# Token loads one block further ahead on GpSimd, and two deviations of the norms ahead of the first key evacuations on ScalarE

**Profiler page.** One profiled execution on the slowest core, in us unless ns is written; L12 is line 12 of the kernel. 1 busy time (PEld: TensorE's weight loads), 2 busy tenths in 40 slices (PEclk: granted clock), 3 DMA queues, 4 the chain that ended last, 5 costly groups with the idle time before them and its releaser, 6 DMA issues.

```text
span 973.3 us, 19546 instructions
## 1 busy us (share of the span) xinstructions
PE 824.5 (85%) x7246; PEld 685.7 (70%) x7246; DVE 744.1 (76%) x1812; ACT 578.3 (59%) x1476; POOL 132.1 (14%) x199
## 2 busy tenths in 40 slices
PE   6899998967976649999898158999999988789997
PEld 5688886545555539999898125887777876677886
DVE  4689887697487587887665565888888878899896
ACT  4688884554264236776664127888888876044434
POOL 0000001032032032443223101111111110000000
PEclk9999999979899559999889669999999987799999
DMA  7233320210100165666650402111111030000001
GB/s 270 67 99 99 100 78 1 78 54 1 65 2 2 55 243 198 220 223 213 238 195 23 151 0 108 45 45 45 30 38 45 23 131 1 0 1 1 1 1 44
DMA packets 28829, 78.66 MB, mean 81 GB/s; under 512 B 5624, under 2 KB 10752, under 8 KB 24256
## 3 DMA queue, kind: packets, MB, share of 16 engines
q1 hardware_dynamic: 26528, 71.39, 21.4%
q0 software_dynamic: 2208, 6.03, 1.8%
HBM read 61.81 MB, written 13.50 MB: 77 GB/s over the span
## 4 chain that ended last, share of the span: by engine, by line
PE 64%; DVE 17%; ACT 9%; issue 5%; DMA 3%; POOL 1%; SPq 1%; ACTq 0%; DVEq 0%; POOLq 0%
PE ps L649 28%; PE ps L679 7%; PE ps L1020 6%; PE ps L685 6%; PE ps L628 4%; PE ps L693 3%; ACT e L1309 2%; PE ps L839 2%; DMA xs<-moe_in,source 2%; PE ps L638 1%; DVE self_max L1839 1%; DVE stat L1615 1%; ACT kts L1243 1%; PE ps L1119 1%; DVE mx L1764 1%
## 5 line engine op out<-in xcount | busy, mean ns | idle before, releaser
L1309 ACT ACTIVATE e<-ps,mx 128x256 f32<-128x256 f32 x256 | 120.2, 488 | 22.8 <-DVE mx L1764 22.4
L1764 DVE TENSOR_REDUCE mx<-ps 128x4 f32<-128x1024 f32 x64 | 78.2, 1223 | 32.4 <-PE ps L679 32.2
L679 PE MATMUL ps<-kts,QM 32*128 32x256 f32 x768 | 89.9, 401 | 6.0 <-DVE mx L1716 3.2
L649 PE MATMUL ps<-ctx_hi,kv_hi 128*128 128x256 f32 x192 | 59.9, 312 | 20.8 <-DMA ctx_lo<-ctx_parts 13.6
L2081 DVE TENSOR_TENSOR w_lo<-big_a,w_hi 128x1024 fp32r<-128x1024 f32 x60 | 72.0, 1221 | 1.3 <-ACT w_hi L1454 1.2
L1454 ACT ACTIVATE w_hi<-big_a 128x1024 fp32r<-128x1024 f32 x60 | 62.1, 1057 | 18.3 <-PE ps L1020 17.4
L649 PE MATMUL ps<-xb_hi,w_hi 128*128 128x256 f32 (+1 forms) x240 | 70.1, 292 | 3.0 <-DVE xb_lo L2063 1.5
L679 PEld LDWEIGHTS ps<-kts,QM 32*128 32x128 f32 x768 | 54.8, 184 | 24.3 <-issue 17.2
L649 PE MATMUL ps<-xb_hi,w_lo 128*128 128x256 f32 (+1 forms) x240 | 69.4, 289 | 0.0
L649 PE MATMUL ps<-xb_lo,w_hi 128*128 128x256 f32 (+1 forms) x240 | 69.4, 289 | 0.0
L1265 ACT ACTIVATE p<-p,mx 128x256 f32<-128x256 f32 x128 | 63.4, 501 | 2.5 <-DVE mx L1716 2.5
(11 more groups left out here) (266 smaller groups left out, 2503.2 us busy)
## 6 DMA issues: line engine op xcount, KB each, us to landing
big_a<-in_we SPq DMA_DIRECT2D x30, 1024.0 KB, 5.1
ctxs<-in_ctxT SPq DMA_DIRECT2D x16, 256.0 KB, 3.4
ctx_parts<-ctx_hi SPq DMA_DIRECT2D x16, 256.0 KB, 2.0
ctx_parts<-ctx_lo SPq DMA_DIRECT2D x16, 256.0 KB, 2.5
ctx_hi<-ctx_parts SPq DMA_DIRECT2D x16, 256.0 KB, 2.7
ctx_lo<-ctx_parts SPq DMA_DIRECT2D x16, 256.0 KB, 3.1
big_a<-big_a SPq DMA_DIRECT2D x8, 256.0 KB, 2.5
big_b<-moe_out SPq DMA_DIRECT2D x8, 256.0 KB, 4.3
```

Of the source, the lines that this page charges most:

```text
L649: i = pe.matmul(out, w[wp][w0], x[xp][x0], start=start and n == 0, stop=stop and n == 2)
L679: return pe.matmul(ps[:, bank, half * SK:(half + 1) * SK], QM[32 * r:32 * r + 32, mp, g, b * 2 * S:(b + 1) * 2 * S], kts[32 * r:32 * r + 3 ...
L1309: i = act.activation((e1, e2)[mp][:, u % 4, r * SK:(r + 1) * SK], ps[:, r, mp * SK:(mp + 1) * SK], ACT.Exp, bias=mx[:, u % 4, n:n + 1], ac ...
L1764: dve.tensor_reduce(mx[:, u % 4, 4 * hp:4 * hp + 4], ps[:, 2 * hp:2 * hp + 2, :].rearrange("p r (m n) -> p (r m) n", m=2), X_AXIS, ALU.max ...
```

**Starting point.**

| what | us |
|---|---|
| median of 3 runs | 975.27 (970.38 to 987.8) |
| the profiled execution: its time, its span | 975.07, 973.3 |
| TensorE busy (matmul) | 824.5 (85%) |
| VectorE busy | 744.1 (76%) |
| ScalarE busy | 578.3 (59%) |
| GpSimd busy | 132.1 (14%) |
| expert blocks, first to last matmul | about 361 to 528 |
| 484 to 490 us: TensorE busy, granted clock | 6.00, 0.50 |
| 511 to 520 us: TensorE busy, granted clock | 8.83, 1.00 |

**Task.**

```python
h = layernorm(x + o, g1, b1)
probs = softmax(h @ wg); topv, topi = top_k(probs, 2)       # 8 experts, 2 per token
h1 = gelu(einsum('bsd,edf->ebsf', h, w1) + bb1)             # w1 8 x 256 x 1024
y = einsum('ebsf,efd->ebsd', h1, w2) + bb2
x = x + layernorm(h + einsum('ebsd,bse->bsd', y, w), g2, b2)
# layer 1, cross attention, key = ctx_1024 (16 x 256 x 256)
q1, q2 = (heads(layernorm(x) @ w.T) for w in (q1_w, q2_w))
k1, v1 = heads(key @ kv1_w.T); k2 = heads(key @ kv2_w.T)[0]
attn = softmax(q1 @ k1.T * SCALE) - lam * softmax(q2 @ k2.T * SCALE)
```

**Patch.** GpSimd issues four blocks of gathers ahead of the loop instead of three, and in the loop the gather of block b+4 instead of b+3 ahead of the scatter of block b. The waits inside a gather and a scatter stay. ScalarE evacuates the first two key projections after the first two deviations (first norm, pairs 0 and 1) instead of before all deviations. A semaphore is merged as well: the step that codes the tokens now counts on the same one as the row comparisons.

```diff
-            def deviations(norms=1):
+            def deviations(norms=1, between=None):
                 for stage, pair in staggered(2 * norms):
                     if stage % 2 == 0:
 ...
                         deviation(pair)
+                        if between and (stage, pair) == (0, 1):
+                            between()
 ...
             drain_kv = kv_drain(st["l1x"], 2, None)
             first = kv_first(2)
-            drain_kv(*first[0])
-            drain_kv(*first[1])
-            deviations(2)
+            deviations(2, lambda: (drain_kv(*first[0]), drain_kv(*first[1])))
 ...
-            for b in range(3):
+            for b in range(4):
                 gather(b)
             pool.wait_ge(s_ids, 2)
             for b in range(NBLK):
-                if b + 3 < NBLK:
-                    gather(b + 3)
+                if b + 4 < NBLK:
+                    gather(b + 4)
                 scatter(b)
 ...
-            pe.wait_ge(s_coded, 1)
             for n in range(PICKS):
                 if n % 4 == 0:
-                    pe.wait_ge(s_same, n // 4 + 1)
+                    pe.wait_ge(s_same, n // 4 + 2)
 ...
-            dve.tensor_scalar(coded[:, :, 1, :], started[:], k("token"), None, ALU.mult).then_inc(s_coded, 1)
+            dve.tensor_scalar(coded[:, :, 1, :], started[:], k("token"), None, ALU.mult).then_inc(s_same, 1)
```

More of the change, by code:

```diff
@@ L358, in build @@
         s_gwT = sem("gate_weights_transposed")
-        s_coded = sem("tokens_coded")
-        s_same = sem("rows_compared")
+        s_same = sem("row_codes_ready")
         s_ids = sem("rows_tokens_ready")
```

**Estimate beforehand.** The prediction took VectorE's pace behind the experts and TensorE's token waits in the narrow expert blocks to lie on the path that sets the end: 975.3 - 7.4 - 3.5 - 3 = about 961 us, between 954 and 969.

**Effect.** New time over old: 0.9847, so faster.

The changed kernel takes 957.97 us (median of 4 runs, 955.01 to 959.87) against 973.62 us before (median of 4, 970.38 to 987.8). The ratio is 0.9847, with a 95% interval of 0.9802 to 0.9893. It is faster by about 1.5%, and clear of the noise. The forecast was 961 us, between 954 and 969. The ratios here leave out executions more than 1.5% above the fastest of the same kernel (before the change the one of 987.8 us), so a ratio is not the quotient of the two medians beside it.

What follows compares the result with a forecast made beforehand.

Steps and rivals of the forecast that it cites:

- The norms: Behind the experts, nearly all of the 7.41 us idle time before VectorE's first reciprocal goes: 7.4 us.
- the third root: Behind the experts, ScalarE's third deviation waits at most about 1 us for the evacuations; VectorE needs it some 5 us later.
- The token waits: In the narrow expert blocks, all three waits of TensorE for gathered tokens go: 3.5 us.
- The clock: Matmuls after the longest token wait ran at half clock, costing about 6 us; about half counted as gained, 3 us.
- The other side: TensorE gets half clock elsewhere: 24 us more would cost 12 us, ending at about 976 us; no separate chance given.
- The merged semaphore: Shared by the token coding step and the row comparisons; claimed to move nothing.

**Why the prediction was right, and which term was too small.**

**The main cause.** The kernel is faster because two engines that take their work in program order no longer hold back what the bounding engine waits for: GpSimd's token load no longer stands behind a store, and ScalarE's first square roots no longer stand behind two key evacuations. Of the gain inside the traces, 10.7 us come from the expert blocks (3.5 us of waiting for tokens and about 6.8 us of half clock behind the longest wait) and 7.1 us from the norms behind them; 0.7 us come later, and 3.2 us were lost at the start, where the change doesn't act. With only the gathers moved the expert stretch shrank by 10.5 us, with only the deviations moved the stretch of the norms shrank by 7.4 us.

**The norms: right, 7.4 us forecast.** The step was that VectorE's idle 7.41 us ahead of its first reciprocal go nearly whole. After the change the reciprocal follows the variances without idle time. From the evacuation of the last expert output but one to the first maximum of the scores the changed kernel needs 57.0 us instead of 64.1. The forecast that the third root would be late by about 1 us, without harm, had the right end and too small a number: its variances were there at 542.16 us and it was taken at 544.37 us, 2.2 us later. Of this, 1.2 us is the second key projection, which took 2.9 us at half clock (granted 0.50 from 537 to 544 us) where it had taken 1.7 us before. VectorE wanted it at 547.78 us.

**The token waits: right, 3.5 us forecast.** The step was that all three waits of TensorE for gathered tokens go. The gather (the load of token rows by index) that had been issued at 472.77 us behind a scatter (the store of an earlier block's results) now starts 0.50 us after the transposes that free its buffer, 10.9 us earlier against the same transposes. TensorE has no wait for tokens left in the narrow blocks.

**The clock: the mechanism was right, the size was halved.** The forecast left open whether the clock would stay up once the gap is gone, and counted 3 us of about 6. It did stay up, and it measured more. In the kernel before, TensorE stood idle for 2.51 us up to 478.11 us and was then granted the lower of its two levels for about 13.7 us: it ran at 1.2 instead of 2.4 GHz. Half of that, 6.8 us, is the loss. The row of TensorE's timeline with the wait in brackets, and the rows of the windows behind it, all of the kernel before (a row of the windows: window, length, busy time and instructions of TensorE, its weight loads, VectorE, ScalarE and GpSimd, then the granted clock, the share of the DMA engines, GB/s):

```profile
478.11 0.44 PE L986 MATMUL ps<-con,xs 128*128 128x128 f32 x2 [2.51 <-DMA xs<-moe_in,source]
```

```profile
478.00:481.00 3.00, 2.89 (x22) 2.89 (x22) 1.48 (x3) 0.38 (x1) 2.45 (x2) 0.81 0.93 287
481.00:484.00 3.00, 3.00 (x15) 3.00 (x15) 0.00 (x0) 1.14 (x4) 0.29 (x1) 0.50 0.84 340
484.00:487.00 3.00, 3.00 (x17) 3.00 (x15) 1.95 (x3) 1.99 (x2) 0.00 (x0) 0.50 0.17 60
487.00:490.00 3.00, 3.00 (x15) 3.00 (x15) 1.46 (x2) 0.05 (x2) 0.00 (x0) 0.50 0.33 41
490.00:493.00 3.00, 3.00 (x16) 3.00 (x15) 0.30 (x1) 1.42 (x5) 0.00 (x0) 0.50 0.75 309
493.00:496.00 3.00, 3.00 (x27) 3.00 (x26) 2.97 (x4) 2.25 (x5) 0.76 (x1) 0.91 0.01 3
```

In such a row the time at half clock is twice the missing share: 2 x (1 - 0.81) x 3 = 1.1 us, then 12 us from 481 to 493 us, then 2 x (1 - 0.91) x 3 = 0.5 us. The changed kernel has 1.00 from 478 to 490 us:

```profile
478.00:490.00 12.00, 12.00 (x108) 12.00 (x108) 10.14 (x14) 9.79 (x20) 2.99 (x3) 1.00 0.92 313
```

So 3.5 + 6.8 = 10.3 us of the 10.7 us are named. That the gap is the reason, and not the heavy transfers at the same time, was shown from both sides. With the tokens as late as before but the gap filled with about 2.7 us of idle products on TensorE, the clock stayed at 1.00 and the expert stretch became 6.1 us shorter. With one single gather put back behind its scatter in the changed kernel, the wait returned (2.07 us), the clock fell for about 17 us, and the kernel took 966.85 us, 8.9 us more than the changed one. Each trace is one execution; that the single late load costs this much is also in the medians, over 10 runs from 962.66 to 968.83 us.

The Trainium skill, "TensorE: Matmul & The Clock Gate", in its part on HAM oscillation, tells the same mechanism for another kernel: a wait for a transfer lets the clock fall, the work behind it starts slow, and the loss is the throttled time times the share of clock that is missing. This case's trace agrees, with 13.7 us at half clock and 6.8 us lost. The wait behind which the clock fell here lasted 2.51 us.

**The other side.** The forecast named half clock in other places, 24 us more of it, as the strongest way to no gain. A little of it came: the 16 matmuls of the first query projections took 9.32 instead of 8.85 us, and the first projection in the cross attention took 2.72 instead of 1.67 us. Together that is 1.5 us, far from the 12 us that it would have needed.

**Why 958 and not 961.** The clock term was 3 us and should have been nearly 7; with 6.8 us in its place, and the other terms (7.4 and 3.5) as they were, the sum gives 957.6 us. That this lies so close to the measured 957.97 us is partly luck. The sum starts from 975.3 us, while the four runs of the kernel before have a median of 973.62 us; and in the traces the experts and the norms gave 17.8 us, of which the slower start took 3.2 us back.

Not settled is how the parts add up in whole executions. By the intervals of the ratios the gathers alone are worth 5 to 19 us, the deviations alone 10 to 21 us and the whole change 10 to 19 us, which is too wide to say. Executions of the kernel before lie between 964.47 and 991.53 us, so the stretches in the traces (10.5 and 7.4 us for the parts, 10.7 and 7.1 us together) are the better measure.

**The merged semaphore** moved nothing that the traces show, as forecast: the row comparisons beside it take 3.13 us in both. No run changed it alone.

**What to carry to other kernels.**

On an engine that issues transfers in order, put the load that frees itself early ahead of the store that waits for a late result, and check that the load's own wait is always over before the store's. Price a short wait of TensorE with the clock behind it: here 2.5 us of waiting cost 6.8 us more. Where two engines meet at a small step (a square root of two columns), look at what stands ahead of it in that engine's order; a wait there for a third party's transfer becomes the bounding engine's wait.

**What the runs showed of the hardware that was not expected.**

- All three traces with a gap of 2.07 to 2.91 us before block 11 had the clock fall behind it, and all three without such a gap did not. Two shorter waits for a later block in the same stretch (1.2 us in the kernel with the long gap filled, 1.3 us in the kernel with only the deviations moved) had no fall behind them.
- The time at half clock behind a gap of 2.51, 2.91 and 2.07 us was 13.7 us, 6.8 us and 17.1 us, with TensorE busy nearly all of that time. The price of a gap, half of that time, thus lay between 3.4 and 8.6 us, and the shortest of the three gaps (2.07 us) had the longest fall behind it. The three kernels differ in the order of gathers or square roots, not in TensorE's work on the experts; with one trace of each, what sets the length stays open.
- The half clock can begin after the work has resumed: in the kernel before, TensorE resumed at 478.11 us, and from 478 to 481 us the granted clock was still 0.81 in the mean, 0.50 only after that.
- The table load of ScalarE for the square root moved with the order. Before, it came behind the evacuations, at 550.65 us, and its 1.28 us were part of VectorE's wait; with the roots first it ran at 524.03 us, in idle time.
